# The first stage of a small language model written out as a pipeline of seven parts over as many turns

**Trace summary.** How to read it: one execution, slowest core, us unless ns; L and a number is a source line. 1 busy time by engine, 2 the same in 40 slices (tenths; PEclk the granted TensorE clock), 3 DMA queues, 4 the chain that set the end, 5 groups by cost and what they waited for, 6 DMA issues and landing times. The chain is left out here.

```text
span 4776.1 us, 79185 instructions
## 1 busy us (share of the span) xinstructions
PE 3987.9 (83%) x24162; PEld 1435.4 (30%) x24162; DVE 3636.6 (76%) x8224; ACT 3198.9 (67%) x5743; POOL 1831.9 (38%) x2585
## 2 busy tenths in 40 slices
PE   3554555699999999999999999999999999999954
PEld 1222222123333333333333333333333333333323
DVE  4666666688888888888888888888888888888729
ACT  1222222178878888877887888887788788888744
POOL 4343331223343433333334443333343344333338
PEclk7666667599999999999999999999999999999975
DMA  3112111223222232222322222232222222223112
GB/s 106 52 58 64 50 58 40 75 80 94 84 84 91 84 92 89 91 88 84 95 84 85 90 86 91 89 92 87 84 95 84 87 88 88 91 87 95 50 58 67
DMA packets 388026, 386.64 MB, mean 81 GB/s; under 512 B 104280, under 2 KB 341256, under 8 KB 385904
## 3 DMA queue, kind: packets, MB, share of 16 engines
q1 hardware_dynamic: 381472, 369.15, 25.0%
q0 software_dynamic: 6144, 12.60, 1.0%
HBM read 234.92 MB, written 146.53 MB: 80 GB/s over the span
## 5 line engine op out<-in xcount | busy, mean ns | idle before, releaser
L576 DVE TENSOR_REDUCE mx<-s_ps 128x1 f32<-128x512 f32 x4096 | 2613.8, 682 | 612.3 <-PE s_ps L313 602.1
L477 ACT ACTIVATE probs<-st_ps 128x512 f32<-128x512 f32 x4096 | 2243.7, 605 | 756.8 <-PE st_ps L301 745.2
L313 PE MATMUL s_ps<-k_ops,q_ops 48*128 48x512 bf16 x4096 | 1301.2, 387 | 19.0 <-DMA k_ops<-scr_k 3.7
L301 PE MATMUL st_ps<-q_ops,k_ops 51*128 51x512 bf16 x4096 | 1198.8, 383 | 36.2 <-ACT probs L477 35.7
L325 PE MATMUL o_ps<-probs,v_ops 128*32 128x512 f32 x8192 | 1094.5, 606 | 72.7 <-ACT oT_raw L482 72.5
L301 PEld LDWEIGHTS st_ps<-q_ops,k_ops 51*128 51x128 bf16 x4096 | 274.8, 94 | 1147.6 <-ACT probs L477 924.8
L716 POOL CAST m_parts<-mxT 128x32 bf16<-128x32 f32 x128 | 27.1, 212 | 1087.2 <-DVE mxT L582 1087.2
L313 PEld LDWEIGHTS s_ps<-k_ops,q_ops 48*128 48x128 bf16 x4096 | 298.1, 94 | 328.0 <-DVE mx L576 264.8
L1147 ACT ACTIVATE t_probs<-t_st_ps 125x512 f32<-125x512 f32 x256 | 145.0, 595 | 281.4 <-PE t_st_ps L1067 280.1
L746 POOL TENSOR_SCALAR o_neg<-o_norm,ndw 128x512 f32<-128x512 f32 x64 | 99.8, 1559 | 577.8 <-DVE o_norm L593 577.8
L393 PE MATMUL work_ps<-wt,u 128*128 128x128 f32 x2048 | 299.7, 291 | 4.7 <-ACT u L520 4.7
(11 more groups left out here) (194 smaller groups left out, 4454.7 us busy)
## 6 DMA issues: line engine op xcount, KB each, us to landing
scr_q<-parts SPq DMA_DIRECT2D x384, 128.0 KB, 1.9
scr_k<-parts SPq DMA_DIRECT2D x384, 128.0 KB, 1.9
q_ops<-scr_q SPq DMA_DIRECT2D x512, 96.0 KB, 2.3
k_ops<-scr_k SPq DMA_DIRECT2D x512, 96.0 KB, 2.3
wt<-in_w_tail SPq DMA_DIRECT2D x64, 708.0 KB, 4.5
xs<-x_hist SPq DMA_DIRECT2D x64, 256.0 KB, 2.8
xt<-x_hist SPq DMA_DIRECT2D x64, 256.0 KB, 2.8
x_hist<-x SPq DMA_DIRECT2D x64, 256.0 KB, 2.0
```

Of the source, the lines that this page charges most:

```text
L301: mm(st_ps[t % 3][:], k_ops[par][rows, g // 2, kt * P:(kt + 1) * P], q_ops[par][rows, g // 2, :], start=True, stop=True).then_inc(st_ready, 1)
L313: mm(s_ps[t % 3][:], q_ops[par][rows, g // 2, qt * P:(qt + 1) * P], k_ops[par][rows, g // 2, :], start=True, stop=True).then_inc(s_ready, 1)
L477: A(probs[:, s % 4, n % 4, :], st_ps[t % 3][:], ACT.Exp, scale=SCALE).then_inc(exp_done, 1)
L576: V.reduce_max(mx[:, f, c:c + 1], s_ps[t % 3][:], AX.X).then_inc(s_taken, 1)
```

**Old kernel.**

| what | value |
|---|---|
| time before, median of 3 runs | 4775.08 us (4770.69 to 4775.34) |
| the profiled execution, its own time | 4777.98 us |
| its span in the trace | 4776.1 us |
| first stage, from the start to the first transfer of the second stage | 890.04 us |
| busy in the stretch 300 to 800 us, of each 100 us: PE, DVE, ACT | 49 to 55, 65 to 69, 26 to 28 us |
| the same, POOL | 25 to 35 us |
| granted TensorE clock in that stretch, share of full speed | 0.64 to 0.70 |
| granted TensorE clock, 1000 to 1100 us (second stage) | 0.97 |

**Task.**

```python
h = tok(x)                                  # h[t] = sum of 3 table rows, by x[t-1], x[t], x[t+1]
h = h + attn0(layernorm(h), source, ...)    # 8 heads of 16, 250 keys that are the same for all sequences
h = h + ffn0(layernorm(h), and/or/xor ...)  # gate layer, below
h = h + attn1(layernorm(h), ...)            # 4 layers of differential attention with an MLP
h = h + quantised(layernorm(h), weight, bias)

# ffn0: four "nibbles" are the index of the first feature over 0.5 in a group of 16; for each token
y_op = relu(x_ge @ w1_op + b1_op) @ w2_op + b2_op     # op = and, or, xor; only column 64 is used, for rows lo and hi
sel  = y_and if is_and else (y_or if is_or else y_xor)
out  = x_bd with 2 * one_hot(clip(round(sel), 0, 15)) added, where the token is marked
```

**Patch.** A turn now works on seven sequences: gathering the rows of s0, queries of s1, maxima of s2, exponentials and weighing of s3, output projection and its normalisation of s4, gate layer of s5, last normalisation and stores of s6. Sixteen sequences take 22 turns, written out one after the other, with no loop. Buffers between the parts are doubled or quadrupled. The gate's hidden layer is computed with units on the partitions (eight matmuls of 120 units by 512 tokens), its ReLU is eight ScalarE activations, and its second layer two groups of four fp32 matmuls on TensorE, turned back and summed by one VectorE reduction. The three normalisations are ScalarE activations with a scale and a shift that GpSimd works out. All steps of splitting queries and maxima are on GpSimd. The maxima are turned by VectorE, in blocks of 32 by 32, and stored in four transfers instead of one.

```diff
+            def stage_q(s):
+                sp.wait_ge(q_split, 4 * (s + 1))
+                sp.nop(nofuse=True)
+                sp.wait_ge(q_loaded, 16 * s)
+                sp.nop(nofuse=True)
+                for c in range(COMBOS):
+                    sp.dma_start(scr_q[c], q_parts[:, Q_PART[c], :]).then_inc(q_stored, 16)
+                sp.wait_ge(q_stored, 16 * COMBOS * (s + 1))
+                sp.nop(nofuse=True)
+                sp.wait_ge(st_ready, count(16 * (s - 1)))
+                sp.nop(nofuse=True)
+                sp.dma_start(q_ops[s % 2][0:CROWS0], scr_q.rearrange("c (e h) t -> (c e) h t", h=HEADS)).then_inc(q_loaded, 16)
+            def stage_maxima(s):
+                sp.wait_ge(m_split, 4 * (s + 1))
+                sp.nop(nofuse=True)
+                sp.wait_ge(m_loaded, 16 * s)
+                sp.nop(nofuse=True)
+                for b in range(4):
+                    sp.dma_start(scr_m[:, :, 32 * b:32 * b + 32].rearrange("k c t -> c k t"),
+                                 m_parts[32 * b:32 * b + 32, :, :]).then_inc(m_stored, 16)
+                sp.wait_ge(m_stored, 64 * (s + 1))
+                sp.nop(nofuse=True)
+                sp.dma_start(q_ops[s % 2][CROWS0:MROWS0], scr_m.rearrange("k (h a) t -> k h (a t)", h=HEADS)).then_inc(m_loaded, 16)
+            for turn in range(TURNS + 1):
...
+                if live(turn - 2):
+                    stage_maxima(turn - 2)
+                if live(turn - 1):
+                    stage_q(turn - 1)
...
+            def hidden(s, k):
+                i, c = k // 4, k % 4
+                if k == 0:
+                    pe.wait_ge(fT_done, s + 1)
+                    pe.wait_ge(gates_loaded, 16 * COMBOS)
+                pe.wait_ge(relu_done, 8 * s + k)
+                mm(hid_ps[0:CHUNK, :], gate_ops[:, i, c * CHUNK:(c + 1) * CHUNK], fT[:], start=True, stop=True).then_inc(hid_ready, 1)
+            def gate_out(s, i):
+                pe.wait_ge(relu_done, 8 * s + 4 * i + 4)
+                if i == 0:
+                    pe.wait_ge(yc_done, s)
+                    pe.wait_ge(w_out_loaded, 16)
+                for c in range(4):
+                    last = mm(y_ps[32 * c:32 * c + VW, :], w_out[:, c, i, :], hid[0:CHUNK, i, c, :], start=i == 0, stop=i == 1)
+                last.then_inc(gate_ready, 1)
...
+            def turn(n):
+                s1, s2, s3, s4, s5 = n - 1, n - 2, n - 3, n - 4, n - 5
+                free = (oq_taken, 2 * min(n - 3, SEQS)) if n > 3 else (qf_done, max(n - 1, 0))
+                if live(s4):
+                    turn_o(s4, *free)
+                    project_o(s4)
+                    free = (h1_done, s4 + 1)
+                if live(s5):
+                    turn_features(s5, *free)
+                    free = (fT_done, s5 + 1)
+                def tiles(*ts):
+                    for t in ts:
+                        if live(s3):
+                            score_t(s3, t)
+                def maxima(*ts):
+                    for t in ts:
+                        if live(s2):
+                            score(s2, t)
+                def gate(k):
+                    if live(s5):
+                        hidden(s5, k)
+                def weighed(k):
+                    if live(s3):
+                        weigh(s3, k)
+                tiles(0, 1)
+                gate(0)
+                maxima(0, 1)
+                tiles(2)
+                gate(1)
+                maxima(2, 3)
+                tiles(3)
+                gate(2)
+                tiles(4)
+                maxima(4, 5)
+                weighed(0)
+                gate(3)
+                tiles(5)
+                gate(4)
+                tiles(6)
+                if live(s5):
+                    gate_out(s5, 0)
+                gate(5)
+                tiles(7)
+                maxima(6, 7)
+                gate(6)
+                tiles(8)
+                weighed(1)
+                maxima(8)
+                gate(7)
+                tiles(9)
+                maxima(9)
+                if live(s1):
+                    turn_y(s1, *free)
+                    free = (yT_done, s1 + 1)
+                tiles(10)
+                if live(s5):
+                    gate_out(s5, 1)
+                maxima(10)
+                if live(s1):
+                    project_q(s1)
+                    free = (qf_done, s1 + 1)
+                tiles(11)
+                maxima(11)
+                if live(s3):
+                    turn_quad(s3, 0, *free)
+                    free = (oq_taken, 2 * s3 + 1)
+                tiles(12)
+                maxima(12)
+                weighed(2)
+                tiles(13)
+                maxima(13)
+                if live(s5):
+                    turn_gate(s5, *free)
+                    free = (y_taken, s5 + 1)
+                tiles(14)
+                maxima(14)
+                tiles(15)
+                maxima(15)
+                weighed(3)
+                if live(s3):
+                    turn_quad(s3, 1, *free)
+                    free = (oq_taken, 2 * s3 + 2)
+                if n == 1:
+                    project_keys()
+                return free
...
+            def scale_rows(dst, src, i):
+                for a in range(QT):
+                    last = A(dst[:, a, :], src[:, a, :], ACT.Identity, bias=shift[:, i, a:a + 1], scale=rstd[:, i, a:a + 1])
+                return last
+            def normalise_out(s):
+                act.wait_ge(r2_done, s + 1)
+                act.wait_ge(h2_done, s + 1)
+                act.wait_ge(x_stored, 16 * s)
+                scale_rows(x_out, h2[s % 2], 2).then_inc(x_done, 1)
...
+            def relu(s, k):
+                i, c = k // 4, k % 4
+                act.wait_ge(hid_ready, 8 * s + k + 1)
+                act.wait_ge(gate_ready, count(2 * (s - 1) + i + 1))
+                A(hid[0:CHUNK, i, c, :], hid_ps[0:CHUNK, :], ACT.Relu).then_inc(relu_done, 1)
...
+            def turn(n):
+                s1, s3, s4, s5, s6 = n - 1, n - 3, n - 4, n - 5, n - 6
+                def tiles(*ts):
+                    if live(s3):
+                        exps(s3, *ts)
+                def gate(k):
+                    if live(s5):
+                        relu(s5, k)
+                if live(s4):
+                    copy_o(s4)
+                if live(s6):
+                    normalise_out(s6)
+                if live(s5):
+                    copy_features(s5)
+                tiles(0, 1)
+                gate(0)
+                tiles(2)
+                gate(1)
+                tiles(3)
+                gate(2)
+                tiles(4)
+                if live(s4):
+                    normalise_gate(s4)
+                gate(3)
+                tiles(5)
+                gate(4)
+                tiles(6)
+                gate(5)
+                tiles(7)
+                gate(6)
+                if live(s1):
+                    normalise_y(s1)
+                tiles(8)
+                if live(s3):
+                    copy_quad(s3, 0)
+                gate(7)
+                tiles(9)
+                if live(s1):
+                    copy_y(s1)
+                tiles(10)
+                if live(s5):
+                    copy_gate(s5)
+                if live(s1):
+                    keep_q(s1)
+                tiles(11, 12, 13, 14, 15)
+                if live(s3):
+                    copy_quad(s3, 1)
+                if n == 1:
+                    act.wait_ge(k_ready, 1)
+                    A(kf[:], work[:, 0:S_KEYS], ACT.Identity, bias=par[:, BK0:BK0 + 1]).then_inc(kf_done, 1)
...
+            def turn_maxima(s):
+                dve.wait_ge(s_taken, 16 * (s + 1))
+                dve.wait_ge(m_split, count(4 * (s - 1) + 2))
+                V.transpose(mxT[:], mx[:]).then_inc(mxt_done, 1)
...
-                if b is not None:
-                    for t in range(2 * QT):
-                        tile, i = t // 2, t % 2
-                        dve.wait_ge(hid_ready, b * 2 * QT + t + 1)
-                        for o in range(OPS3):
-                            last = V.scalar_tensor_tensor(out=gated[:, i, o * GE:(o + 1) * GE], in0=s_ps[i][:, o * GE:(o + 1) * GE],
-                                                          scalar=0.0, in1=par[:, W2G0 + o * GE:W2G0 + (o + 1) * GE],
-                                                          op0=ALU.max, op1=ALU.mult, accum_out=y[:, tile, i, o:o + 1])
-                        last.then_inc(hid_taken, 1)
...
+            def gated(s):
+                x = x_bd[s % 2]
+                dve.wait_ge(yc_turned, s + 1)
+                V.reduce_sum(y[:], work[:].rearrange("p (a c w) -> p a w c", a=QT, c=4)[:, :, 0:2 * OPS3, :], AX.X).then_inc(y_taken, 1)
+                dve.wait_ge(y_taken, s + 1)
+                y4 = y[:].rearrange("p a (i o) -> p a i o", i=2)
...
+            def turn(n):
+                s1, s2, s3, s4, s5 = n - 1, n - 2, n - 3, n - 4, n - 5
+                def scores(*ts):
```

(292 more changed lines are left out.)

474 lines of the change are left out of this document (139 added, 335 removed).

**Forecast.** The old stage was taken as bound by a serial tail, the new by a loop between turns: 15 plus about 21 us and the next split, some 38 a turn, saving about 145 in all; 4630 us, between 4545 and 4710.

**Effect.** The edit cost 0.53% of the run time.

The kernel takes 4800.22 us (median, 4795.83 to 4806.67), against 4775.34 us for the kernel before on the same chip: a ratio of 1.0053, 95% interval 1.0038 to 1.0068. It is slower by 25 us, half a per cent. In the profiled execution the span is 4798.0 us, and the first stage ends, by the first transfer of the second, at 915.89 us instead of 890.04. What follows the stage took 3882 us, 4 us less than before, so the whole loss lies in the first stage.

The account below looks back on a forecast made before the run.

Parts of the forecast that it names:

- The serial tail: First stage before the change: sequence b's chain from attention output to gate runs alone behind the scores; ScalarE idles 17 us a turn.
- the forecast's sum: Loop between full turns of the first stage: 15 us, then about 21 us, then the next split, some 38 us a turn.
- Busy sums of three engines: Full turns of the first stage: VectorE about 27 us with waits, ScalarE about 24, GpSimd about 28, allowing 24 to 28.
- 15 us from the split of the maxima to the next turn's first score: Between turns: SyncE stores and loads the maxima's parts, only then the queries, whose load alone takes 5.1 us; estimated 15 us.
- 21 us from the first score to the next split: Rest of the loop: 16 maxima of 0.65 us and VectorE's work between them, about 21 us.
- Start and end: Shorter turns at both ends cost less than the two old tail turns, making 144 us saved about 145 in all.
- The way to the other side: GpSimd's in-order list holds the maxima's split behind gathers, roots and query splits: turns of 52 us, 4850 us; slower 0.06.

**Why the prediction was wrong.**

The forecast was 4630 us, 145 less than before; measured was 25 us more, 4800.

The main cause is a loop from one turn to the next that the new pipeline leaves closed through DRAM, with TensorE at the lower clock inside it. SyncE's list stores and loads the maxima of one sequence and only then stores and loads the queries of the next, which were ready earlier; TensorE stands 8.3 us of a turn for them and then works 23.5 us at 1.2 GHz. With only the order of those transfers turned round the kernel took 4667.0 us, 133 us less than the change and 109 less than before. With the order left and TensorE given extra matmuls in the wait it took 4714.9 us, 85 us less than the change. The two gains overlap and cannot be added, since with the order turned round the clock also came back early in seven turns. Wait and clock together ate all that the overlap had gained.

Point by point:

- **The serial tail bounds the old stage, and moving its links beside other sequences' scores relieves the engines.** Held in part. In the kernel as changed no turn with all seven parts came under 46 us. Once the transfers' order was turned round, seven of ten took 37.2 to 37.7 us, where 38 was forecast for all; that is no proof of the forecast's sum, for in such a turn 7.1 us pass from the store of the maxima to the first score and 30.3 us from there to the next store, where the sum had 15 and 21.
- **Busy sums of three engines, 24 to 28 us a turn.** In the turn from 318 to 370 us VectorE was busy 23.8 us (22 forecast), ScalarE 22.3 (24 forecast), GpSimd 22.5 in its own instructions (28 forecast with the gaps between the gathers). These terms were sound. But TensorE was left out. It was busy 35.8 us of a turn of 52, against 25.5 of 50 before: it took on the gate's second layer (two groups a turn, each of four fp32 matmuls in the program and eight in the trace, 1.94 us at the lower clock), and most of its turn ran at a granted clock of 0.5.
- **15 us from the split of the maxima to the next turn's first score, through the transfers.** Right: 317.8 to 333.5 us, 15.7 us.
- **21 us from the first score to the next split, taken from VectorE's maxima and the work between them.** This is the step that failed. It took 36.5 us to the store behind the split (333.5 to 370.0). VectorE's own work in it was 21.1 us, as forecast; what the sum put at nothing is VectorE's standing for TensorE. In the first 23.5 us TensorE, not VectorE, set the pace: it was busy for all but 0.1 us at half clock, while VectorE was busy for 10.8. With the clock held up by extra matmuls in the wait the same stretch took 27.9 us (359.9 to 387.8), so 8.6 us of the 15.5 missing are the clock. Of the other 7, VectorE still stands about 5 us for matmuls at the full clock, and 2.4 us pass from the turned maxima (385.4) to their store: GpSimd first works out the scale and shift of a normalisation, and only then splits the maxima.
- **Start and end cost less than the two tail turns of before.** Wrong. The first maxima are stored 16 us later: the keys are projected only behind the first sequence's queries, and their load is issued at 65.6 us instead of 31.7. The first queries, split by 51.9 us, are stored only behind it, from 66.0 us. The end takes 29 us more: after the last maxima four more turns run, of 32, 28, 25 and 11 us, where two did before. In the later ones the gate of one sequence runs alone, a matmul into the one buffer and a ReLU out of it in turn, as the timeline of TensorE after the change shows (idle time and releaser in brackets):

```profile
861.96 0.68 PE L1133 MATMUL t_hid_ps<-fT,gate_ops 48*120 48x512 bf16 x1 [0.69 <-ACT hid L1294]
863.33 0.68 PE L1133 MATMUL t_hid_ps<-fT,gate_ops 48*120 48x512 bf16 x1 [0.69 <-ACT hid L1294]
864.69 0.68 PE L1133 MATMUL t_hid_ps<-fT,gate_ops 48*120 48x512 bf16 x1 [0.69 <-ACT hid L1294]
```

  These 45 us stand in every run of the new pipeline (first store at 96.7 to 100.4 us, drain of 95.1 to 95.5 us); no run took them away.
- **The way to the other side that was named: the maxima's split held up behind GpSimd's gathers and query splits, turns of 52 us and 4850 us in all.** The kernel did become slower, and most of its turns did take 51 to 52 us, but not in that way, so the agreement is chance: ahead of its last normalisation's scale and the split GpSimd stood 4.2 us waiting for VectorE's statistics, with its gathers and the query split done.

The sum then reads: 15 turns saved 19 us where about 144 were forecast, and fill and drain cost 45 us where less than nothing was; 26 us more in the stage of the profiled runs.

Of the clock the Trainium skill says, on the page "TensorE: Matmul & The Clock Gate", Part 1, that "the default state is throttled, and activity releases the throttle". The run with extra matmuls agrees in direction: more work in the wait, and 1.00 behind it. In the kernel as changed, however, 23.4 busy us of 23.5 did not release it, so a busy engine in this profile is no proof of the higher level.

**What to carry to other kernels.**

When a serial chain is cut into a pipeline, look for the longest loop that closes from one turn to the next and add it up link by link, with every engine in it at the clock that the trace grants there, and with the waits for the others between one engine's own instructions; the busy sums of the engines are only a floor. An in-order list of transfers that serves two chains belongs in the order in which their data become ready: here two calls exchanged turned 25 us lost into 109 us gained. And count fill and drain turn by turn: with 16 items, a pipeline of seven parts pays for them visibly.

**What the runs showed of the hardware that was not expected.**

TensorE's clock did not come back merely because the engine was busy: after a wait of 8.3 us it was at 0.5 for 23.5 us with 23.4 us busy, and came to 1.00 only from about 357 us on. With 48 matmuls of 96 rows by 250 columns in the wait (8.04 us) it was 1.00 right behind them. In the ten turns with all seven parts of the run with the changed order it fell though TensorE never idled longer than 3.4 us at a time, and the time to its return differed from turn to turn though the list of work was the same: three turns took 44 to 45 us, seven 37.5. The kernel as changed shows the same once: in one of its ten such turns, the one of 46.4 us, the clock was up again by 296.8 us, 9 us after the wait for the queries (eight matmuls of the gate in 1.06 us). What makes the difference was not settled.
